# Graph network on one core: a third of the block copies in the send stage, gates over stacked heads, and the last section of the last stage peeled

## The chip, the cores and the metric

The kernel runs on one core of a Trainium2 chip. The metric is the device time of one execution in microseconds (us); the median of three runs of the kernel before is 2893.03 us (2890.74 to 2899.70).

## The reference

3125 nodes with 32 features, 50000 edges sorted by destination, three attributes per edge. What is computed:

```python
h = relu(layernorm(x))
# layer 0: attention with 4 heads, then a GRU cell
feat = (h @ W_gat).reshape(N, 4, 32)
e = leaky_relu(el[src] + er[dst], 0.2)           # per head
ee = exp(e - segment_max(e, dst)[dst])
agg = segment_sum(feat[src] * ee / segment_sum(ee, dst)[dst], dst)
gi = agg.reshape(N, 128) @ W_ih.T + b_ih ; gh = h @ W_hh.T + b_hh
r, z = sigmoid(...); n = tanh(i_n + r * h_n); x = x + elu((1 - z) * n + z * h)
# layer 1: three spline convolutions (basis of 5 x 5 x 5 = 125 knots)
h = elu(spline_conv(ones, edges, attr, 64 features))
h = elu(spline_conv(h, edges, attr, 64 -> 64))
t = elu(h @ w3 + b3) @ w4 + b4
x = x + spline_conv(relu(layernorm(x)), edges, clip(attr + t[col] - t[row], 0, 1), 32 -> 32)
```

## The kernel before

Nodes stand in 25 chunks (`NC`) of 126 (`CN`), which are 21 blocks (`BPC`) of 6 nodes. A section is 128 x 21 edge slots of one chunk; here each of both orders of the edges has 25 sections. Every engine runs its own program of loops over sections. `link` makes VectorE wait for the operation that it has just issued. Semaphores between engines count sections, groups (three of 7 blocks, `NGR`) or blocks.

The stages, each one block of the program, follow each other:

1. *Sort* (`build_sort`): ranks of the edges, scatter into `edges`, tables of sections (`sect_count`, `starts`, `walk`).
2. *Send* (`build_send`): per section of 17 x 128 edges SyncE loads `slot` (L947), VectorE makes one-hots and the basis, TensorE and ScalarE make `load`, and GpSimd scatters it with 17 indirect DMAs (L1010). VectorE fills `load` again only when the scatters of the section before have landed. One buffer of `slot`: the next load waits for `slot_used`. SyncE also copies sections 0 and 1 of the other order into `slots` (`pad_blocks`, L838), between its slot loads 1, 2 and 3: for each section it reads the chunk, the layer and 21 block starts into registers and issues 21 copies of 4 KB from DRAM to DRAM.
3. *Middle* (`build_mid`): the 64-feature convolution. SyncE's loop (L1355 to L1363) is: wait until the copies of section s have landed (L1348), wait for `slot_used`, load the slots of s (L1331), copy the blocks of s + 1. GpSimd gathers 21 times 128 rows (L1384), each group once ScalarE has made its index (L1395) and VectorE has mixed the group's rows of the section before. ScalarE waits for the next section's slots before it makes the index, and only behind that does it copy the PSUM banks of the section at hand (L1434). VectorE begins a section with `mid_node` (L1221). Beside it, the first 13 sections find the maxima of attention, and the other 12 weigh the messages (`section_and_sums`), which are summed in `gacc`, [33, 25, 504], with the four heads innermost.
4. *Nodes* (`build_nodes`): a network over quarters of 4 chunks (`average`, `elu2`, `bias3`, `elu3` on VectorE, three products on TensorE), and between its steps the gates: per chunk 4 products on TensorE (L1830), a maximum and a reciprocal of 4 columns (`share`), a scaling on ScalarE and 3 multiply-adds of 96 columns (`gates_out`, L1894). Then the GRU cell and the layer norm over all chunks, starting at L1969.
5. *Last* (`build_last`): the 32-feature convolution over sections; afterwards 25 products turn `acc` (L2156), VectorE scales and adds (L2239, L2242), and two DMAs write the output.

## Time and profile before

| what | us |
|---|---|
| median of the runs | 2893.03 |
| profiled execution / its span | 2902.19 / 2900.4 |
| PE, DVE, ACT, POOL busy | 1587.6, 1768.9, 597.0, 1920.1 |
| send stage | 671 to 1256 |
| middle stage | 1256 to 2066 |
| node stage | 2066 to 2190 |
| last stage | 2190 to 2900 |

The busy times are means over stages with different limits, and no engine is busy for more than 66% of the span. POOL is GpSimd, whose 1867 indirect DMAs are nearly all of its time; DVE is VectorE, ACT ScalarE, PE TensorE, SP SyncE. "SPq" rows are DMA issues of SyncE's queue; register reads and waits are not listed, so they show as time between rows.

### The profile page before, as it was taken

What the parts mean: (1) busy time and instruction counts of PE and PEld (TensorE: products, weight loads), DVE (VectorE), ACT (ScalarE), POOL (GpSimd) and SP (SyncE); (2) the same over time, 40 slices, a digit from 0 to 9 for tenths busy, and PEclk for the clock granted to TensorE, in tenths of its full rate; (3) what the DMA queues carried; (4) which work ended last, traced back from release to release, by engine and by line L of the source; (5) the groups of instructions that cost most, each with busy time, mean ns of one, the idle gap of its engine ahead of it and who ended that gap; (6) DMA issues with size and microseconds to landing.
All of it is one profiled execution on the core that took longest, in us unless ns stands there. A gap on an engine that the chain in (4) does not pass through costs nothing. (4 is left out here: it accounts for less than half of the span.)

```text
span 2900.4 us, 50351 instructions
## 1 busy us (share of the span) xinstructions
PE 1587.6 (55%) x13294; PEld 1290.2 (44%) x13294; DVE 1768.9 (61%) x5870; ACT 597.0 (21%) x1584; POOL 1920.1 (66%) x1908
## 2 busy tenths in 40 slices
PE   5400000145566655637877879888773555555555
PEld 5300000034555545525555556655553544455444
DVE  6897677713444444457786767776365666666664
ACT  1000000011111111113323333333121222222222
POOL 0177777775777777777776766766005777777774
PEclk9999999998777777768988988998656767777777
DMA  4733222101000000022222222222101111111111
GB/s 135 241 104 103 84 69 67 35 3 43 18 17 17 17 16 16 16 53 52 59 58 49 62 52 48 51 61 48 31 1 20 18 18 17 18 18 17 18 18 15
DMA packets 194793, 130.99 MB, mean 45 GB/s; under 512 B 136213, under 2 KB 169892, under 8 KB 194534
## 3 DMA queue, kind: packets, MB, share of 16 engines
q1 hardware_dynamic: 127502, 71.60, 9.4%
q0 software_dynamic: 59744, 36.22, 8.1%
q10 hardware_dynamic: 7476, 22.46, 2.4%
q14 instruction: 54, 0.43, 0.1%
q8 instruction: 17, 0.28, 0.0%
HBM read 102.39 MB, written 30.61 MB: 46 GB/s over the span
## 5 line engine op out<-in xcount | busy, mean ns | idle before, releaser
L2070 POOL DMA_INDIRECT last_rows<-node,next_index x525 | 517.0, 985 | 284.5 <-issue 281.4
L1384 POOL DMA_INDIRECT mid_rows<-h1rows,next_index x525 | 544.9, 1038 | 210.3 <-issue 154.4
L476 POOL DMA_INDIRECT edges<-rec,srow x392 | 401.0, 1023 | 256.0 <-issue 128.2
L1010 POOL DMA_INDIRECT drows<-load,posd x425 | 439.5, 1034 | 142.1 <-issue 120.3
L2132 PE MATMUL last_bank<-last_mixed,last_bas 128*125 128x192 f32 x1050 | 304.2, 468 | 317.0 <-DVEq L2210 317.0
L1464 PE MATMUL mid_bank<-mid_mixed,mid_bas 128*125 128x384 f32 x1050 | 407.5, 547 | 102.2 <-ACT mid_sums L1434 52.5
L2132 PEld LDWEIGHTS last_bank<-last_mixed,last_bas 128*125 128x125 f32 x1050 | 272.3, 283 | 339.3 <-issue 312.8
L1464 PEld LDWEIGHTS mid_bank<-mid_mixed,mid_bas 128*125 128x125 f32 x1050 | 217.5, 213 | 266.7 <-ACT mid_sums L1434 72.0
L1434 ACT COPY mid_sums<-mid_bank 125x384 f32<-125x384 f32 x525 | 253.5, 490 | 168.0 <-PE mid_bank L1464 165.0
L1248 DVE TENSOR_TENSOR mid_mixed<-mid_oh,mid_rows 128x384 f32<-128x384 f32 x525 | 252.6, 552 | 37.6 <-DMA mid_rows<-h1rows,next_index 37.5
L2100 ACT COPY last_sums<-last_bank 125x192 f32<-125x192 f32 x525 | 170.2, 324 | 484.0 <-PE last_bank L2132 482.0
L533 PE MATMUL sort_bank<-pg_hi,hist 75*128 75x7 bf16 x784 | 43.7, 168 | 392.8 <-DVEq L719 392.8
L1081 PE MATMUL send_bank<-oh,bas 128*126 128x126 f32 x850 | 151.3, 361 | 173.8 <-DVE bas L1158 173.8
L1081 PEld LDWEIGHTS send_bank<-oh,bas 128*126 128x126 f32 x850 | 147.3, 276 | 176.2 <-issue 176.2
L533 PEld LDWEIGHTS sort_bank<-pg_hi,hist 75*128 75x128 bf16 x784 | 42.5, 104 | 393.9 <-DVEq L719 393.9
L596 DVE SCALAR_TENSOR_TENSOR blkrow<-blkrow,blk_g,ltri 128x128 f16<-128x128 f16 x728 | 201.0, 353 | 0.9
L1475 PE MATMUL mid_bank<-mid_sums,w 125*64 125x126 f32 x3200 | 177.9, 272 | 7.5 <-ACT mid_sums L1434 7.5
L1475 PEld LDWEIGHTS mid_bank<-mid_sums,w 125*64 125x64 f32 x3200 | 172.0, 137 | 15.5 <-ACT mid_sums L1434 15.5
L1143 DVE COPY load<-slot 128x6 f32<-128x6 f32 (+1 forms) x75 | 13.0, 173 | 213.4 <-DMA drows<-load,posd 213.4
L1248 DVE TENSOR_TENSOR last_mixed<-last_oh,last_rows 128x384 f32<-128x384 f32 (+1 forms) x300 | 132.3, 503 | 2.6
L1064 PE MATMUL send_bank<-ident,oh 128*126 128x128 f32 x425 | 74.2, 304 | 81.9 <-DVE oh L1129 76.3
L2200 DVE TENSOR_TENSOR last_pos<-moved,last_rows 128x21 f32<-128x21 f32 x75 | 14.9, 199 | 155.1 <-DMA last_rows<-node,next_index 155.1
(341 smaller groups left out, 2485.0 us busy)
## 6 DMA issues: line engine op xcount, KB each, us to landing
blkrow<-key_rows SPq DMA_DIRECT2D x28, 896.0 KB
drow<-drows ACTq DMA_DIRECT2D x26, 798.0 KB
lorow<-key_rows SPq DMA_DIRECT2D x28, 525.0 KB
drows<-empty_d SPq DMA_DIRECT2D x1, 10773.0 KB, 63.2
slots<-edges SPq DMA_DIRECT2D x546, 4.0 KB
mid_rows<-h1rows,next_index POOLq DMA_INDIRECT x525
last_rows<-node,next_index POOLq DMA_INDIRECT x525, 2.4
drows<-load,posd POOLq DMA_INDIRECT x425, 2.2
```

What stands on the lines that cost most here:

```text
L476: nc.gpsimd.indirect_dma_start(edges_dram[:, :], bass.IndirectOffsetOnAxis(ap=srow[h][:, t:t + 1], axis=0), rec[h][:, t, :], None, bounds_ ...
L596: return nc.vector.scalar_tensor_tensor(row, row, block, ltri[:, :], ALU.is_equal, ALU.mult, accum_out=in_tile[k][:, t:t + 1])
L1010: nc.gpsimd.indirect_dma_start(drows_dram[:, :], bass.IndirectOffsetOnAxis(ap=posd[g][:, b:b + 1], axis=0), load[g][:, b, :], None, bounds ...
L1081: last = nc.tensor.matmul(bank[5][0:K + 1, 0:CN], bas[:, t, :], oh[:, t, :], start=(t == 0), stop=(t == DT - 1))
L1248: last = nc.vector.tensor_tensor(t.mixed[g][:, b:b + n, :, :], t.oh[:, g * GB + b:g * GB + b + n, :].unsqueeze(3).to_broadcast([P, n, NB, ...
L1384: nc.gpsimd.indirect_dma_start(rows[g][:, b, :], None, h1_dram[:, :], bass.IndirectOffsetOnAxis(ap=t.index[g][:, b:b + 1], axis=0)).then_i ...
L1434: nc.scalar.copy(t.sums[:, :, b * NB:(b + 1) * NB], bank[b % 3][0:K, 0:NB * HID].rearrange("k (n f) -> k f n", n=NB)).then_inc(sum_set, 1)
L1464: nc.tensor.matmul(bank[b % 3][0:K, 0:NB * HID], t.bas[g][:, b - g * GB, :], t.mixed[g][:, b - g * GB, :, :].rearrange("p j f -> p (j f)") ...
L1475: last = nc.tensor.matmul(bank[3][at:at + HID, 0:CN], k.w[0:K, i, :], t.sums[:, i, :], start=(i < 2), stop=(i >= HID - 2))
L2070: nc.gpsimd.indirect_dma_start(rows[g][:, b, :], None, node3_dram[:, :], bass.IndirectOffsetOnAxis(ap=t.index[g][:, b:b + 1], axis=0)).the ...
L2100: nc.scalar.copy(t.sums[:, :, b * NB:(b + 1) * NB], bank[b % 3][0:K, 0:NB * FEAT].rearrange("k (n f) -> k f n", n=NB)).then_inc(sum_set, 1)
L2132: nc.tensor.matmul(bank[b % 3][0:K, 0:NB * FEAT], t.bas[g][:, b - g * GB, :], t.mixed[g][:, b - g * GB, :, :].rearrange("p j f -> p (j f)" ...
```

## The change

- *Copies.* The middle stage copies blocks 0 to 13 (`MID_BLOCKS`) of sections 3 and up. The send stage copies section 2 whole, ahead of its loop, and in the loop, behind each slot load, blocks 14 to 20 of section s; one more lap, for section 25, stands behind the loop.
- *Gates.* `masked` and `gacc` hold heads outside of nodes. In the node stage ScalarE sends the sums row to DRAM, and loads it back over the 32 rows of each head (`den`), puts the heads below each other (`num`, 128 rows) and the weights likewise (`wst`). VectorE divides in two pieces (12 and 13 chunks) after rounds 3 and 5 of the network; TensorE makes one product per chunk, ScalarE copies four chunks at a time.
- *Last section.* TensorE's and VectorE's loops end one section early; the last one is written out, with 19 of the turning products behind its group 1. The output leaves in three DMAs. Two counts are added in the sort stage.

```diff
@@ -33,6 +33,7 @@
...
+MID_BLOCKS = 14
...
@@ -662,6 +663,8 @@
...
+            link(nc.vector.tensor_scalar(scount[:, 5:6], scount[:, 0:1], -1.0, None, ALU.add))
+            link(nc.vector.tensor_scalar(scount[:, 6:7], scount[:, 0:1], -2.0, None, ALU.add))
...
@@ -828,13 +831,13 @@
...
-def pad_blocks(nc, sp, k, s, edges_dram, slots_dram, copied):
+def pad_blocks(nc, sp, k, s, edges_dram, slots_dram, copied, b0=0, b1=BPC):
...
-        k.starts[0:1, bass.ds(c * BPC, BPC)], engines=[sp.engine], min_val=0, max_val=MAXD * DROWS)
-    for b, first in enumerate(firsts):
+        k.starts[0:1, bass.ds(c * BPC + b0, b1 - b0)], engines=[sp.engine], min_val=0, max_val=MAXD * DROWS)
+    for b, first in enumerate(firsts, b0):
@@ -949,6 +952,7 @@
...
+            padded_sections = sp.value_load(k.sect_count[0:1, 0:1], min_val=NC, max_val=MAXSEC - 2)
@@ -973,10 +977,25 @@
...
+            def pad_late(s):
+                pad_blocks(nc, sp, k, s, edges_dram, slots_dram, copied, MID_BLOCKS, BPC)
+            def padded_late(s):
+                sp.wait_ge(copied, s * ((BPC - MID_BLOCKS) * 16) + 3 * MID_BLOCKS * 16)
+                sp.nop(nofuse=True)
+            pad_blocks(nc, sp, k, 2, edges_dram, slots_dram, copied)
             with sp.Fori(3, sections) as s:
...
+                padded_late(s)
+                pad_late(s)
+            with sp.Fori(sections, padded_sections + 1) as s:
+                padded_late(s)
+                pad_late(s)
+                padded_late(s + 1)
@@ -1280,7 +1299,7 @@
...
-            "p (b j q) -> p b j q", j=NB, q=HEADS)
+            "p (b q j) -> p b q j", j=NB, q=HEADS)
@@ -1341,15 +1360,14 @@
...
             def pad(s):
-                pad_blocks(nc, sp, k, s, edges_dram, slots_dram, copied)
+                pad_blocks(nc, sp, k, s, edges_dram, slots_dram, copied, 0, MID_BLOCKS)
             def padded(s):
-                sp.wait_ge(copied, s * (BPC * 16))
+                sp.wait_ge(copied, s * (MID_BLOCKS * 16))
...
-            sp.sem_inc(copied, BPC * 16)
+            sp.sem_inc(copied, 2 * MID_BLOCKS * 16)
...
-            pad(2)
...
             with sp.Fori(2, pairs) as s:
@@ -1362,9 +1380,7 @@
...
-            sp.wait_ge(copied, sections * (BPC * 16))
-            sp.nop(nofuse=True)
+            padded(sections)
...
@@ -1633,16 +1649,18 @@
...
-                    masked[:, :, :, :], ohd[:, :, :].unsqueeze(3).to_broadcast([P, B2, NB, HEADS]),
-                    wexp[:, :, :].unsqueeze(2).to_broadcast([P, B2, NB, HEADS]), ALU.mult))
+                    masked[:, :, :, :], ohd[:, :, :].unsqueeze(2).to_broadcast([P, B2, HEADS, NB]),
+                    wexp[:, :, :].unsqueeze(3).to_broadcast([P, B2, HEADS, NB]), ALU.mult))
...
             def add_sums(i, link):
...
-                    sl = gacc[:, bass.ds(chunk(1, i * 2 + (h - 2)), 1), :].rearrange("f c w -> f (c w)")
-                    link(nc.vector.tensor_tensor(sl, sl, bank[6 + h][0:FEAT + 1, 0:BPC * NB * HEADS], ALU.add))
+                    sl = gacc[:, bass.ds(chunk(1, i * 2 + (h - 2)), 1), :].rearrange(
+                        "f c (q b j) -> f (c q) b j", q=HEADS, j=NB)
+                    link(nc.vector.tensor_tensor(sl, sl, bank[6 + h][0:FEAT + 1, 0:BPC * NB * HEADS].rearrange(
+                        "f (b q j) -> f q b j", q=HEADS, j=NB), ALU.add))
             def section_and_maxima(s, first):
...
@@ -1791,15 +1811,27 @@
...
-            def first_head(c):
-                act.wait_ge(rden_set, c + 1)
-                nc.scalar.mul(gi[:, c, :], gate_bank[c % NGATE][0:CN, 0:G3], rden[:, c % NGATE, 0:1]).then_inc(head_set, 1)
+            def gates_out(q):
+                act.wait_ge(gi_done, q + 1)
+                n = width(q) // CN
+                nc.scalar.copy(gi[:, 4 * q:4 * q + n, :].rearrange("n c g -> n (c g)"),
+                               gate_bank[q % 3][0:CN, 0:n * G3]).then_inc(gi_out, 1)
+            act.dma_start(den_dram[:, :].rearrange("(o h) (c n) -> o c h n", o=1, n=CN),
+                          gacc[FEAT:FEAT + 1, :, :].rearrange("o c (h n) -> o c h n", n=CN)).then_inc(heads_in, 16)
+            act.wait_ge(heads_in, 16)
+            for h in range(HEADS):
+                act.dma_start(den[h * FEAT:(h + 1) * FEAT, :, :].rearrange("f c n -> f (c n)"),
+                              den_dram[h:h + 1, :].to_broadcast([FEAT, NC * CN])).then_inc(heads_in, 16)
+            for h in range(HEADS):
+                act.dma_start(num[h * FEAT:(h + 1) * FEAT, :, :],
+                              gacc[0:FEAT, :, h * CN:(h + 1) * CN]).then_inc(heads_in, 16)
+            for h in range(HEADS):
+                act.dma_start(wst[h * FEAT:(h + 1) * FEAT, :], k.wc[0:FEAT, h, 0:G3]).then_inc(heads_in, 16)
...
-            first_head(0)
-            first_head(1)
             for q in range(NQ):
@@ -1807,13 +1839,13 @@
...
-                first_head(2 * q + 2)
-                first_head(2 * q + 3)
+                if q >= FIRST_GATES:
+                    gates_out(q - FIRST_GATES)
...
-            for c in range(2 * NQ + 2, NC):
-                first_head(c)
+            for q in range(NQ - FIRST_GATES, NQ):
+                gates_out(q)
@@ -1822,14 +1854,14 @@
...
         def _(pe):
-            def gates(c):
-                if c >= NGATE:
-                    pe.wait_ge(gi_out, c - (NGATE - 1))
-                for h in range(HEADS):
-                    last = nc.tensor.matmul(
-                        gate_bank[c % NGATE][0:CN, h * HW:(h + 1) * HW],
-                        gacc[:, c, :].rearrange("f (n h) -> f n h", h=HEADS)[:, :, h], k.wc[:, h, :], start=True, stop=True)
+            def gates(q):
+                pe.wait_ge(num_set, 1 if 4 * q + width(q) // CN <= SPLIT else 2)
+                if q >= 3:
+                    pe.wait_ge(gi_out, q - 2)
+                for c in range(width(q) // CN):
+                    last = nc.tensor.matmul(gate_bank[q % 3][0:CN, c * G3:(c + 1) * G3],
+                                            num[:, 4 * q + c, :], wst[:, :], start=True, stop=True)
...
             def add_halves(q):
@@ -1858,42 +1890,30 @@
...
-            gates(0)
-            gates(1)
-            gates(2)
             for q in range(NQ):
-                gates(2 * q + 3)
...
-                gates(2 * q + 4)
+                if q >= FIRST_GATES:
+                    gates(q - FIRST_GATES)
...
-            gates(2 * NQ + 3)
...
-            for c in range(2 * NQ + 4, NC):
-                gates(c)
+            for q in range(NQ - FIRST_GATES, NQ):
+                gates(q)
...
         def _(dve):
...
-            def share(c):
-                ps = gate_bank[c % NGATE][0:CN, 0:HEADS * HW].rearrange("n (h g) -> n h g", h=HEADS)
-                dve.wait_ge(gi_done, c + 1)
-                link(nc.vector.tensor_scalar(rden[:, c % NGATE, :], ps[:, :, G3:HW].rearrange("n h o -> n (h o)"), 1e-30,
-                                             None, ALU.max))
-                link(nc.vector.reciprocal(rden[:, c % NGATE, :], rden[:, c % NGATE, :]))
-                dve.sem_inc(rden_set, 1)
-            def gates_out(c):
-                dve.wait_ge(head_set, c + 1)
-                for h in range(1, HEADS):
-                    link(nc.vector.scalar_tensor_tensor(gi[:, c, :], gate_bank[c % NGATE][0:CN, h * HW:h * HW + G3],
-                                                        rden[:, c % NGATE, h:h + 1], gi[:, c, :], ALU.mult, ALU.add))
-                dve.sem_inc(gi_out, 1)
+            def normalise(piece):
+                c0, c1 = ((0, SPLIT), (SPLIT, NC))[piece]
+                if piece == 0:
+                    dve.wait_ge(heads_in, (1 + 3 * HEADS) * 16)
+                link(nc.vector.tensor_scalar(den[:, c0:c1, :], den[:, c0:c1, :], 1e-30, None, ALU.max))
+                link(nc.vector.reciprocal(den[:, c0:c1, :], den[:, c0:c1, :]))
+                nc.vector.tensor_tensor(num[:, c0:c1, :], num[:, c0:c1, :], den[:, c0:c1, :], ALU.mult).then_inc(num_set, 1)
@@ -1933,29 +1953,19 @@
...
-            share(0)
-            share(1)
-            gates_out(0)
-            share(2)
-            gates_out(1)
             for q in range(NQ):
...
-                share(2 * q + 3)
-                gates_out(2 * q + 2)
...
-                share(2 * q + 4)
-                gates_out(2 * q + 3)
...
-            share(2 * NQ + 3)
-            gates_out(2 * NQ + 2)
+                if q == FIRST_GATES - 1:
+                    normalise(0)
+                if q == FIRST_GATES + 1:
+                    normalise(1)
...
-            for c in range(2 * NQ + 3, NC):
-                if c + 1 < NC:
-                    share(c + 1)
-                gates_out(c)
+            dve.wait_ge(gi_out, NQ)
             def elu(v, e, i):
@@ -2050,11 +2060,13 @@
...
-            sp.wait_ge(result_set, 2)
-            sp.dma_start(out_dram[0:(NC - 1) * CN, :].rearrange("(c p) f -> p c f", p=CN), res[:, 0:NC - 1, :])\
-              .then_inc(result_out, 16)
+            for n, (c0, c1) in enumerate(((0, 16), (16, NC - 1))):
+                sp.wait_ge(result_set, 2 * n + 2)
+                sp.dma_start(out_dram[c0 * CN:c1 * CN, :].rearrange("(c p) f -> p c f", p=CN), res[:, c0:c1, :])\
+                  .then_inc(result_out, 16)
+            sp.wait_ge(result_set, 5)
...
-            sp.wait_ge(result_out, 32)
+            sp.wait_ge(result_out, 48)
...
         def _(pool):
@@ -2123,12 +2135,20 @@
...
-            def section(s, first):
+            early = pe.value_load(k.sect_count[0:1, 5:6], min_val=NC - 1, max_val=MAXSEC - 3)
+            prior = pe.value_load(k.sect_count[0:1, 6:7], min_val=NC - 2, max_val=MAXSEC - 4)
+            def turn_out(c):
+                tile, at = (bank[5], 0) if c == NC - 1 else (bank[6 + c // 16], c % 16 * FEAT)
+                return nc.tensor.matmul(tile[0:CN, at:at + FEAT], acc[:, c, :], k.stack4[:, :], start=True, stop=True)
+            def section(s, first, final=False):
...
-                            pe.wait_ge(sum_set, s * BPC + (b - 2))
+                            pe.wait_ge(sum_set, prior * BPC + (BPC + b - 2) if final else s * BPC + (b - 2))
@@ -2136,6 +2156,13 @@
...
+                    if g == 1 and final:
+                        pe.wait_ge(result_set, 1)
+                        for c in range(16):
+                            last = turn_out(c)
+                        last.then_inc(turned, 1)
+                        for c in range(16, 19):
+                            turn_out(c)
@@ -2148,15 +2175,15 @@
...
-            with pe.Fori(1, sections) as s:
+            with pe.Fori(1, early) as s:
...
-            pe.wait_ge(result_set, 1)
-            for c in range(NC):
-                last = nc.tensor.matmul(bank[6 + c // 16][0:CN, c % 16 * FEAT:(c % 16 + 1) * FEAT], acc[:, c, :],
-                                        k.stack4[:, :], start=True, stop=True)
-                if c in (15, NC - 1):
-                    last.then_inc(turned, 1)
+            section(early, False, final=True)
+            for c in range(19, NC - 1):
+                last = turn_out(c)
+            last.then_inc(turned, 1)
+            pe.wait_ge(result_set, 3)
+            turn_out(NC - 1).then_inc(turned, 1)
...
         def _(dve):
@@ -2182,8 +2209,11 @@
...
-            def section(s, first):
-                link, count = links(dve, last_step, s * LAST_STEPS)
+            early = dve.value_load(k.sect_count[0:1, 5:6], min_val=NC - 1, max_val=MAXSEC - 3)
+            prior = dve.value_load(k.sect_count[0:1, 6:7], min_val=NC - 2, max_val=MAXSEC - 4)
+            def section(s, first, final=False):
+                link, count = links(dve, last_step, early * LAST_STEPS if final else s * LAST_STEPS)
@@ -2204,7 +2234,7 @@
...
-                        dve.wait_ge(sum_done, s * BPC - (NGR - 1 - g) * GB)
+                        dve.wait_ge(sum_done, prior * BPC + (g + 1) * GB if final else s * BPC - (NGR - 1 - g) * GB)
@@ -2213,8 +2243,10 @@
...
-                            link(add_out(s - 1))
+                            link(add_out(prior if final else s - 1))
...
+                            if final:
+                                dve.sem_inc(result_set, 1)
@@ -2226,21 +2258,27 @@
...
-            with dve.Fori(1, sections) as s:
+            with dve.Fori(1, early) as s:
...
+            section(early, False, final=True)
+            def finish(n, tile, c0, c1):
+                dve.wait_ge(turned, n)
+                part = res[:, c0:c1, :]
+                link(nc.vector.tensor_tensor(
+                    part, tile[0:CN, 0:(c1 - c0) * FEAT].rearrange("n (c f) -> n c f", f=FEAT),
+                    k.inv_deg[:, c0:c1].unsqueeze(2).to_broadcast([CN, c1 - c0, FEAT]), ALU.mult))
+                link(nc.vector.tensor_tensor(part, part, k.x1[:, c0:c1, :], ALU.add))
+                dve.sem_inc(result_set, 1)
+            finish(1, bank[6], 0, 16)
...
-            for h, (c0, c1) in enumerate(((0, 16), (16, NC))):
-                dve.wait_ge(turned, h + 1)
-                part = res[:, c0:c1, :]
-                link(nc.vector.tensor_tensor(
-                    part, bank[6 + h][0:CN, 0:(c1 - c0) * FEAT].rearrange("n (c f) -> n c f", f=FEAT),
-                    k.inv_deg[:, c0:c1].unsqueeze(2).to_broadcast([CN, c1 - c0, FEAT]), ALU.mult))
-                link(nc.vector.tensor_tensor(part, part, k.x1[:, c0:c1, :], ALU.add))
-            dve.sem_inc(result_set, 1)
+            finish(2, bank[7], 16, NC - 1)
+            finish(3, bank[5], NC - 1, NC)
...
```

## Rows read from the trace of the kernel before

**Rows 1.** Lines view, whole span: group | busy us, mean ns | idle before, its releasers.

```profile
L1384 POOL DMA_INDIRECT mid_rows<-h1rows,next_index x525 | 544.9, 1038 | 210.3 <-issue 154.4 <-ACT next_index L1395 55.6 <-DVEq L1569 0.3
...
L1010 POOL DMA_INDIRECT drows<-load,posd x425 | 439.5, 1034 | 142.1 <-issue 120.3 <-DVE posd L1144 13.2 <-ACT load L1035 8.5
```

**Rows 2.** Timeline of SyncE's queue, middle stage, 1360 to 1400: start, duration, instruction.

```profile
1365.12 0.34 SPq L1331 DMA_DIRECT2D next_slot<-slots  x1
1377.06 17.56 SPq L838 DMA_DIRECT2D slots<-edges  x21
1397.22 0.34 SPq L1331 DMA_DIRECT2D next_slot<-slots  x1
```

**Rows 3.** Waits, 1300 to 1660: who waited for whom, us, times, longest.

```profile
ACT next_index L1395 <- DMA next_slot<-slots: 120.2, 10, 16.2
```

**Rows 4.** Timeline of VectorE, starts of middle sections 3, 8, 13, 14, 19, 20, 24.

```profile
1362.64 0.19 DVE L1221 TENSOR_TENSOR mid_node<-next_slot,secbase 128x21 f32<-128x21 f32 x1 [0.70 <-issue]
...
1502.81 0.19 DVE L1221 TENSOR_TENSOR mid_node<-next_slot,secbase 128x21 f32<-128x21 f32 x1 [0.69 <-DVE m_el L1607]
...
1657.39 0.19 DVE L1221 TENSOR_TENSOR mid_node<-next_slot,secbase 128x21 f32<-128x21 f32 x1 [0.24 <-DVE er_m L1694]
...
1685.64 0.19 DVE L1221 TENSOR_TENSOR mid_node<-next_slot,secbase 128x21 f32<-128x21 f32 x1 [0.43 <-DVE masked_el L1635]
...
1845.37 0.19 DVE L1221 TENSOR_TENSOR mid_node<-next_slot,secbase 128x21 f32<-128x21 f32 x1 [0.74 <-DVE masked_el L1635]
...
1874.97 0.19 DVE L1221 TENSOR_TENSOR mid_node<-next_slot,secbase 128x21 f32<-128x21 f32 x1 [0.74 <-DVE masked_el L1635]
...
2000.41 0.19 DVE L1221 TENSOR_TENSOR mid_node<-next_slot,secbase 128x21 f32<-128x21 f32 x1 [0.74 <-DVE masked_el L1635]
```

**Rows 5.** Timelines of SyncE, VectorE, ScalarE and GpSimd, send stage, about section 3.

```profile
722.42 14.71 SPq L838 DMA_DIRECT2D slots<-edges  x21
...
739.38 467.54 SPq L947 DMA_DIRECT2D slot<-edges  x22
...
741.68 0.18 DVE L1126 TENSOR_TENSOR node<-slot,secbase 128x17 f32<-128x17 f32 x1 [8.36 <-DMA slot<-edges]
...
748.58 0.34 ACT L1035 COPY load<-send_bank 128x222 f32<-128x222 f32 x1 [0.98 <-PE send_bank L1073]
...
730.79 0.97 POOL L1010 DMA_INDIRECT drows<-load,posd  x1 [0.30 <-issue]
...
753.47 1.01 POOL L1010 DMA_INDIRECT drows<-load,posd  x1 [0.30 <-issue]
```

**Rows 6.** Lines view, then timelines of TensorE and VectorE, node stage (one: send).

```profile
L1894 DVE SCALAR_TENSOR_TENSOR n_gi<-n_bank,n_rden,n_gi 126x96 f32<-126x96 f32 x75 | 23.8, 318 | 7.1 <-ACT n_gi L1797 1.8 <-DVE n_rden L1887 0.5
...
2109.88 1.94 PE L1848 MATMUL n_bank<-n_v,w 64*64 64x504 f32 x2 [0.62 <-DVE n_v L1916]
...
2113.62 2.17 PE L1830 MATMUL n_bank<-wc,gacc 33*126 33x97 f32 x8
...
2115.58 1.75 PE L1855 MATMUL n_bank<-w,n_y 64*126 64x3 f32 x8
...
2071.98 0.18 DVE L1887 RECIPROCAL n_rden<-n_rden 126x4 f32<-126x4 f32 x1
...
1234.99 0.32 DVE L1186 RECIPROCAL inv_deg<-inv_deg 126x25 f32<-126x25 f32 x1
...
2161.76 1.83 DVE L1969 TENSOR_TENSOR n_gi<-n_gi,gh 126x1600 f32<-126x1600 f32 x1
```

**Rows 7.** Windows view, 2070 to 2075: busy per engine, TensorE clock, DMA share, GB/s.

```profile
2070.00:2075.00 5.00, 5.00 (x23) 5.00 (x23) 1.65 (x6) 0.00 (x0) 0.00 (x0) 0.50 0.64 147
```

**Rows 8.** Timelines of TensorE and SyncE, end of the last stage.

```profile
2884.82 8.70 PE L2156 MATMUL last_bank<-stack,acc 128*126 128x32 f32 x50 [1.29 <-DVEq L2235]
...
2894.67 0.42 SPq L2054 DMA_DIRECT2D out_dram<-last_res  x1
2895.14 2.45 SPq L2056 DMA_DIRECT2D out_dram<-last_res  x1
```

21 lines of the change are left out of this document (12 added, 9 removed).

## The prediction

> **What bounds the kernel now.** I read the profile in the order in which the three edits act: first the middle convolution, then the send stage, the node stage and the end.
>
> In the middle stage SyncE does two jobs per section: it loads the slots of the next section and copies 21 blocks into the slots of the one after. Its timeline [rows 2] shows one lap. The slot load is issued at 1365.12. The next thing is the first copy at 1377.06: 11.6 us after the load, in which nothing is issued, and in which the queue reads 23 registers (chunk, layer, 21 block starts; some 0.50 us each). The 21 copies take 17.56 (0.84 each), and 2.6 later, when they have landed, the next load goes out at 1397.22. A lap is 32.1 us. In the wait view of 1300 to 1660 ScalarE stands 120.2 us, ten times, for the slot load to land [rows 3]: its index copies, and behind them its copies of the PSUM banks, wait, and TensorE with them. So SyncE sets the pace once the early slack is used up.
>
> What would set it otherwise is seen where SyncE is not late. VectorE begins a section with `mid_node` [rows 4]. Section 3 begins at 1362.64 and section 8 at 1502.81: 28.03 us each. That is GpSimd's own rate: 525 gathers of 1.038 us with 0.30 between them are 28.1 per section of 21 [rows 1]. Sections 8 to 13 take 154.6 us, 30.9 each. In the second half (sections 14 to 24) ten take 314.8, or 31.48 each, but section 19 to 20 of them (1845.37 to 1874.97) takes 29.60. In that one I followed VectorE through its timeline: it goes from one linked operation to the next with gaps of no more than 1.0 us, so 29.6 is its own serial length.
>
> The send stage is bound by GpSimd: 17 scatters of 1.034 with 0.30 between, 22.7 per section [rows 1]. The last convolution is bound by GpSimd too and no edit touches its rate.
>
> **The change, part by part.**
>
> *Middle stage.* 14 blocks of 21 remain. A lap of SyncE becomes 0.34 + 16 x 0.50 + 14 x 0.84 + 2.6 = 22.7 us. That is 5.3 below GpSimd's 28.0, so SyncE leaves the path and has that much cover. Next late in the first half is GpSimd at 28.03: five sections (8 to 13) take 140.2 and not 154.6. On VectorE three operations for `er_m` stand before section 13; they are hidden while GpSimd leads, so -14. Section 13 to 14 is 28.25 already: 0. Next late in the second half is VectorE at 29.6: 314.8 - 296.0 = -18.8. The last load (section 25's, which ScalarE waits for in section 24) is late by the same 31.5 - 29.6: -1.9. Sum -34.7. Bounds: if VectorE could run at GpSimd's 28.0 it would be -50, if the second half keeps its 31.5 it is -14. The new order of `masked` (heads outside of nodes) leaves element count and output runs alike, and the two `gacc` additions per pair read PSUM in runs of 6. No row here has that pattern; a penalty of 0.2 us each would be +5 over 24, none is 0. I take 0, as the element count is the same.
>
> *Send stage.* Section 2's copies move from the middle stage, where they were not on the path, to just ahead of the loop that loads slots. SyncE's copies for section 1 run from 722.42 for 14.71 (0.70 each), and 2.2 later slot load 3 goes out at 739.38 [rows 5]. Now 23 register reads (11.5) and 21 copies (14.7) come between: the load goes out 26.3 us later. Section 3 then starts on VectorE at 768.0 instead of 741.68, and ScalarE's first `load` ends at 775.2 instead of 748.92. GpSimd, which before started the section's scatters at 753.47, had 4.5 us to spare. So it stands still for 26.3 - 4.5 = 21.8 us, and as it is the bound here nothing wins that back: +21.8. Later laps cost nothing: 9 register reads and 7 copies are 4.5 + 4.9 us, with landing about 12 of a 22.7 us section, and they stand behind the section's slot load. Cover left: 10 us. The last lap and its two waits lie beside the last section. Bounds: +18 (if the register reads overlap the landing) to +27 (no slack). Copies beside scatters may slow these: the same kind of instruction takes 1.038 us in the middle stage and 1.01 or 0.97 in the send stage's rows; 374 scatters by 0.00 to 0.07 is 0 to +26. I take 0, as section 2 ran beside copies from 730.79 to 753.47, 22.7 us, which is the mean.
>
> *Node stage.* It begins at 2066, and the gates are finished when VectorE adds `gh` at 2161.76 [rows 6]. Before, VectorE has 25 x (0.16 + 0.18 + 3 x 0.318) for the gates, and a round of the network takes 10 us since all are in one order. After, that work is gone and a round is TensorE's: 1.94 + 1.94 + 1.75 = 5.6 us. The first exponential waits for ScalarE's 13 DMA issues (about 0.4 each, behind 3 us for the sums' row to land): some 2 us later than before, so the first product is at about 2081, and four rounds with their VectorE ends bring it to 2099.6. There `normalise(0)` stands in VectorE's order. A reciprocal of 25 columns takes 0.32 and of 4 takes 0.18, so 6.55 ns a column: 12 chunks (1512 columns) are 10.0, 13 chunks (1638) 10.9. With the maximum (0.95, 1.0) and the product (1600 columns: 1.83, so 1.7 and 1.9) the two pieces take 12.8 and 13.8. Between them two rounds, 11. After them the rest: last round 3.6, four groups of gates at 2.16 less the short one, 7, and the last copy 0.5, sum 11 to 13. 2099.6 + 12.8 + 11 + 13.8 + 13.4 = 2150.6: -11.1. Nothing hides behind the reciprocals, they are 21 us of the path. Data: heads (3.2 MB), `inv_row`, slots and weights make 4.4 MB; at the 147 GB/s of this stage's first 5 us [rows 7], in which the engines were 0.64 busy, that is 30 us from 2070, at full use 19: landed between 2089 and 2100, just ahead of the wait. Bounds -16 (TensorE at its higher clock) to +5 (data 15 us late).
>
> The Trainium skill, "VectorE: DVE Perf Modes", section "First, the fixed hardware budget", says that a reciprocal is an iterated divide with a repeat count of 8. Eight ordinary columns would be 8.3 ns, where the two rows give 6.55; the trace agrees on the kind (six times an ordinary column), not on the size. By the page the stage would be 5.6 us longer.
>
> *End.* 25 products of 2 passes take 8.70 us, 0.348 each, after the last sum [rows 8]. Now 19 stand in the last section, 6.6 us between the sums of group 1 and of group 2, whose rows GpSimd brings 7 x 1.3 us apart: at most +0.5. Behind the last product come 5 (1.74, beside the last sum) and 1 (0.35); VectorE's two short pieces end about 1.3 after the first. The last DMA, now at 2895.14, goes out at about 2887: -8. Bounds -9.5 to -3 (first run of the peeled code).
>
> *Sort.* Two more linked operations of 0.2: +0.4. Registers for the two new counts: 0.5 each beside waits for DMA.
>
> Sum: -34.7 + 21.8 - 11.1 - 8.0 + 0.4 = -31.6. The profiled execution took 2902.2 (span 2900.4 and 1.8 around it), which becomes 2870.6. The median of the runs lies 9.2 below it; I carry the difference over: 2893.0 - 31.6 = 2861.4.
>
> **Rivals.**
> 1. The second half does not speed up, since VectorE's order then waits for TensorE. For: every pair adds 84 small products and two transposes to TensorE's section. Against: section 19 ran at 29.6. It costs 18.8 + 1.9: 2882.
> 2. The reciprocal goes at 8 ordinary columns of 1.04 ns ((1.83 - 0.16) / 1600) and not at 6.55 ns: 1.8 more for 3150 columns, +5.6, 2867. For: two short rows, 21 columns apart, carry a length 75 times as great. Against: 6.55 is measured. This is what the rule of the page named above would do.
> 3. The heads' 504-byte pieces halve the rate of 147 GB/s on their 1.6 MB: landing 11 us late, VectorE waits at `normalise(0)`: 2872. Each us beyond costs one.
> 4. On the other side: the copies in the send stage slow every scatter they run beside. With 374 scatters the change loses all from 0.084 us each; at 0.12 it is +45 and 2906. For: its landings and the copies' share the DMA engines for 21 sections. Against: section 2.
> 5. The change doesn't do what it says: the slot load is late for its own landing, not for the copies. Then the middle stage keeps its time and the sum is +3: 2896. Against: rows 2, with no gap between landing and load.
>
> **Numbers.** Forecast 0.62 (own range 2850 to 2874), rival 1 0.12, rival 2 0.09, rival 3 0.09, rival 4 0.05, rival 5 0.03. The range of 8 in 10: 2847 to 2880; it takes in the first three rivals nearly whole. 0.3% (8.7 us) is what a measurement of this kernel can tell from no change. Faster 0.91, same 0.04, slower 0.05.
>
> **What would show it.** SyncE: laps with a wait for `slot_used`, 14 copies, no waits of ScalarE for slots. `mid_node` at 28.0 and 29.6 apart. GpSimd: one gap of 22 us in front of the fourth send section, and 22.7 per section after. Two RECIPROCALs of 10 and 11 us; `gh` added 85 us after the stage's start. TensorE: 12 passes after the last sum. I am wrong if the gap is absent, if scatters slow down, or if sections of the second half stay above 30.5.

## The result, and the profile after

The changed kernel takes 2873.84 us (2873.01 to 2876.78) against 2893.03 before (five runs each, those of before 2888.78 to 2899.70): a ratio of 0.9931, 95% interval 0.9921 to 0.9942, 19.2 us less. The forecast was 2861.4, range 2847 to 2880: faster and inside the range, 12.4 us above the forecast. Its profiled execution took 2873.84 (span 2872.1) and is its median; that of before lay 9.2 above its own.

By stage, cut at SyncE's DMA issues (first slot load of the send stage; store of `h1rows`; first `next_slot` load of the middle; `inv_row` load; store of `node`), from the two timelines. The 15.6 us between the store of `h1rows` and that `next_slot` load, the same in both, stand in no row:

| stage | before | after | difference | forecast |
|---|---|---|---|---|
| sort | 671.34 | 668.04 | -3.3 | +0.4 |
| send | 572.36 | 593.13 | +20.8 | +21.8 |
| middle | 806.68 | 769.44 | -37.2 | -34.7 |
| node | 116.97 | 118.83 | +1.9 | -11.1 |
| last | 717.41 | 707.06 | -10.4 | -8.0 |

Four of the five lie within 3.7 us of the forecast; the node stage is 13.0 off.

*Send.* SyncE's timeline of the changed kernel (start, length, line, transfer, count), against [rows 5]:

```profile
718.08 42.32 SPq L841 DMA_DIRECT2D slots<-edges  x42
760.78 0.36 SPq L950 DMA_DIRECT2D slot<-edges  x1
```

42 copies stand in one run, those of sections 1 and 2, and slot load 3 goes out at 760.78 where it went out at 739.38. GpSimd's waits from 660 to 1290 (engine, line, waited for: us in total, times, longest) show what that costs:

```profile
POOL drows L1029 <- ACT load L1054: 45.4, 31, 23.0
```

One wait of 23.0 for `load`. The time from the start of one section of scatters to that of the next is 44.4 across it, and 22.6 on average in the others, as before the change, so the copies of the later laps cost nothing and slow no scatter.

*Middle.* ScalarE's waits from 1300 to 1660, SyncE's timeline of two laps, its waits from 1360 to 2000, and `mid_node` at the start of sections 8, 13, 14 and 24:

```profile
ACT next_index L1411 <- DMA next_slot<-slots: 47.5, 11, 5.1
```
```profile
1360.80 11.57 SPq L841 DMA_DIRECT2D slots<-edges  x14
1381.17 0.34 SPq L1350 DMA_DIRECT2D next_slot<-slots  x1
1389.90 11.54 SPq L841 DMA_DIRECT2D slots<-edges  x14
1409.72 0.34 SPq L1350 DMA_DIRECT2D next_slot<-slots  x1
```
```profile
SPq L1356 <- DVEq L1575: 154.0, 22, 9.2
```
```profile
1520.10 0.19 DVE L1240 TENSOR_TENSOR mid_node<-next_slot,secbase 128x21 f32<-128x21 f32 x1 [0.84 <-DVE m_el L1623]
1661.05 0.19 DVE L1240 TENSOR_TENSOR mid_node<-next_slot,secbase 128x21 f32<-128x21 f32 x1 [0.24 <-DVE er_m L1712]
1687.38 0.19 DVE L1240 TENSOR_TENSOR mid_node<-next_slot,secbase 128x21 f32<-128x21 f32 x1 [0.43 <-DVE masked_el L1651]
1986.36 0.19 DVE L1240 TENSOR_TENSOR mid_node<-next_slot,secbase 128x21 f32<-128x21 f32 x1 [0.74 <-DVE masked_el L1651]
```

The 120.2 us of [rows 3] are 47.5, the longest wait 5.1 and not 16.2. Between the end of the copies (1372.37) and the next load (1381.17) lie 8.8 us, of which landing took 2.6 before [rows 2]: SyncE now waits for `slot_used` (L1356), 22 times and 154.0 us in all. Against [rows 4], sections 8 to 13 take 140.9 (154.6 before, forecast 140.2), 14 to 24 take 299.0 (314.8, forecast 296.0), and from section 24 to the end of the stage 59.8 (65.6).

*Node stage.* It begins at 2046.2. ScalarE's timeline of its first 30 us, then VectorE's, and last ScalarE's first exponential before the change:

```profile
2046.22 1.38 ACTq L1821 DMA_DIRECT2D head_sums<-gacc  x1
2050.19 1.79 ACTq L1825 DMA_DIRECT2D n_den<-head_sums  x4
2052.02 19.38 ACTq L1828 DMA_DIRECT2D n_num<-gacc  x4
2071.43 4.41 ACTq L1831 DMA_DIRECT2D n_wst<-wc  x4
2075.88 0.41 ACT L831 COPY next_index<-next_slot 128x7 uint32<-128x7 uint32 x3 [39.54 <-DMA n_wst<-wc]
2076.19 0.62 ACT L1837 ACTIVATE n_e<-n_e 64x504 f32<-64x504 f32 x1
```
```profile
2076.91 0.68 DVE L1936 SCALAR_TENSOR_TENSOR n_v<-n_e,n_v 64x504 f32<-64x504 f32 x1 [25.00 <-ACT n_e L1837]
2097.07 9.60 DVE L1915 RECIPROCAL n_den<-n_den 128x1512 f32<-128x1512 f32 x1
2120.06 10.39 DVE L1915 RECIPROCAL n_den<-n_den 128x1638 f32<-128x1638 f32 x1
2143.82 1.83 DVE L1979 TENSOR_TENSOR n_gi<-n_gi,gh 126x1600 f32<-126x1600 f32 x1 [7.24 <-ACT n_gi L1818]
```
```profile
2075.86 0.61 ACT L1805 ACTIVATE n_e<-n_e 64x504 f32<-64x504 f32 x1
```

Four DMA issues hold ScalarE 19.38 us. The first exponential comes 30.0 us after the stage's start, where it came at 9.8 before, and VectorE stands 25.0 us for it. The DMA engines are busy all the while (the stretch's length, busy times of PE, PEld, DVE, ACT and POOL, granted clock, DMA share, GB/s):

```profile
2051.00:2071.00 20.00, 0.00 (x0) 0.00 (x0) 0.88 (x3) 0.00 (x0) 0.00 (x0) 0.50 1.03 184
...
2076.00:2096.00 20.00, 17.85 (x32) 5.84 (x32) 14.34 (x26) 5.17 (x11) 0.00 (x0) 0.50 0.04 6
```

*End.* TensorE's and SyncE's last rows, against [rows 8]:

```profile
2865.95 1.78 PE L2144 MATMUL last_bank<-stack,acc 128*126 128x32 f32 x12
```
```profile
2868.89 0.28 SPq L2068 DMA_DIRECT2D out_dram<-last_res  x1
```

12 passes and not 50 stand behind the section's last product: 1.78 us in place of 8.70. Ten of them run beside the last sum (`acc`, at 2866.92), and only two behind it.

### The profile page after: what moved, and what is told of

Same layout as the page of the kernel before. It is cut to its first block and busy times, and to the rows that moved or that the text cites. A ratio compares the mean times of both kernels' runs of the same rounds, so it can differ in the third digit from the quotient of the medians.

```text
span 2872.1 us, 50204 instructions
## 1 busy us (share of the span) xinstructions
PE 1530.0 (53%) x13144; PEld 1246.9 (43%) x13144; DVE 1760.8 (61%) x5755; ACT 594.2 (21%) x1566; POOL 1912.9 (67%) x1908
## 5 line engine op out<-in xcount | busy, mean ns | idle before, releaser
L2152 PE MATMUL last_bank<-last_mixed,last_bas 128*125 128x192 f32 x1050 | 306.3, 470 | 309.5 <-DVEq L2240 309.5
L1480 PE MATMUL mid_bank<-mid_mixed,mid_bas 128*125 128x384 f32 x1050 | 383.4, 524 | 61.5 <-DVEq L1585 57.3
L1480 PEld LDWEIGHTS mid_bank<-mid_mixed,mid_bas 128*125 128x125 f32 x1050 | 210.1, 205 | 212.7 <-DVEq L1585 60.4
```

Source lines behind the costliest of these rows:

```text
L1480: nc.tensor.matmul(bank[b % 3][0:K, 0:NB * HID], t.bas[g][:, b - g * GB, :], t.mixed[g][:, b - g * GB, :, :].rearrange("p j f -> p (j f)") ...
L2152: nc.tensor.matmul(bank[b % 3][0:K, 0:NB * FEAT], t.bas[g][:, b - g * GB, :], t.mixed[g][:, b - g * GB, :, :].rearrange("p j f -> p (j f)" ...
```

## The experiments

Times are medians; the ratio is to the kernel before, run on the same chip. Stages are cut as in the table above.

**1. The kernel before, unchanged.**

> The kernel before, unchanged, profiled a second time. Its first profile took 2902.2 against a median of 2893.0, the profile of the changed kernel 2873.8 and that is its median; so the two profiles differ by 28.3 and the medians by 19.2. Theory A: single executions of the kernel before scatter by some 10 us because SyncE's laps in the middle stage, which bound it, scatter (sort, node and last stage do not); then this profile's time lies anywhere from 2889 to 2900, and its middle stage (806.7 in the first profile) differs from the first by about the same amount as its time, within 2 us. Theory B: a profile costs this kernel 9 us more than a plain run; then this one takes 2902 again with stages within 2 us of the first.

Measured: 2895.85, ratio 1.0006 (0.9996 to 1.0015); the profiled execution took 2896.8. The middle stage took 802.7 and not 806.7, the sort stage 671.5, send 573.4, node 116.9, last 716.0. Theory A holds: 5.4 us less time than the first profile, 4.0 of them in the middle stage. The same program reads 2.6 us above the other runs of itself here, so a single comparison of this size says little below 3 us.

**2 to 4. One edit each.**

> The kernel before with only the change of the block copies (14 of 21 in the middle stage, 7 and all of section 2 in the send stage). My sum: middle -37, send +21, so -16 in stages of the profile. If the three edits are independent, as I hold, the send stage reads 593 us and the middle 770 here too, and node and last stage stay at 117 and 717. Rival: the second half's -19 needs the new order of heads in masked and gacc (it could have been what VectorE gained); then the middle stage reads about 789 and the kernel stays within 3 us of the one before.

> The kernel before with only the gates over stacked heads (the node stage and the order of heads in masked and gacc). From the two profiles I expect +2 in the node stage (119 and not 117), where I had forecast -11, and 0 in the middle stage, which SyncE still bounds. Rival 1: the node stage's loss came from another edit (its start is later or earlier against transfers of the middle stage); then it reads 106 here. Rival 2: the order of masked and gacc slows VectorE; then the middle stage reads 808 to 812.

> The kernel before with only the last section of the last stage peeled and three output transfers. Forecast -8; the profiles say -10.3 (the last stage 707 and not 717). Rival: part of that was the earlier arrival of the last stage's first gathers after the changed node stage; then it is -8 here and the last stage reads 709. Sort, send, middle and node stage stay as before.

| kernel | median | ratio (interval) | send | middle | node | last |
|---|---|---|---|---|---|---|
| before again | 2895.85 | 1.0006 (0.9996 to 1.0015) | 573.4 | 802.7 | 116.9 | 716.0 |
| copies only | 2883.19 | 0.9965 (0.9954 to 0.9976) | 594.4 | 768.6 | 117.0 | 718.8 |
| gates only | 2897.86 | 1.0015 (1.0005 to 1.0024) | 571.8 | 801.4 | 118.0 | 716.5 |
| last section only | 2886.24 | 0.9975 (0.9965 to 0.9985) | 570.3 | 803.7 | 116.9 | 706.8 |

Each edit moves its own stages, and by what the pair of profiles says. The medians add up less well: against 2893.22, the kernel before in this comparison, the three edits give -10.0, +4.6 and -7.0, together -12.4, where the whole change gave -19.2; against the 2895.85 of run 1, the same program as before, they give -20.3. Which of the two is the right base, no run settles. The middle stage gains without the new order of `masked` (768.6), which costs nothing either (801.4). The gates alone make the kernel no faster; their 2897.86 lies 4.6 above the kernel before and 2.0 above its second reading in run 1. Here too four issues take 18.84 us and the first exponential comes at 29.1. The middle stage with 21 blocks took 806.7, 802.7, 801.4 and 803.7 in four profiles; the first, on which the forecast rests, is the longest.

**5. The numerators' transfers on SyncE's queue.**

```diff
@@ nodes, sync, after the load of k.slot
+            for h in range(HEADS):
+                sp.dma_start(num[h * FEAT:(h + 1) * FEAT, :, :],
+                              gacc[0:FEAT, :, h * CN:(h + 1) * CN]).then_inc(w_in, 16)
@@ nodes, scalar
-            for h in range(HEADS):
-                act.dma_start(num[h * FEAT:(h + 1) * FEAT, :, :],
-                              gacc[0:FEAT, :, h * CN:(h + 1) * CN]).then_inc(heads_in, 16)
```

> The changed kernel with the four transfers of the heads' numerators issued from SyncE's queue (idle there) in place of ScalarE's. In the changed kernel they hold ScalarE 19.4 us, and the first exponential starts 30.0 us after the stage's start, where it started 9.8 after it before the change. Theory A: only the issuing blocks; the numbers themselves would have landed in time. Then ScalarE is free some 15 us earlier, the first exponential starts 11 to 16 us after the start, and the node stage takes 118.8 - 15 = 104 (102 to 108); kernel 2859. Theory B: the DMA engines, full between 6 and 25 us after the start, hold everything back, the slot load that ScalarE's index copies wait for too; then the exponential moves by less than 5 us and the stage stays above 113.

Measured: 2856.50, ratio 0.9875 (0.9858 to 0.9891); node stage 106.1. ScalarE's and SyncE's timelines (the stage begins at 2043.8):

```profile
2047.78 1.89 ACTq L1828 DMA_DIRECT2D n_den<-head_sums  x4
2049.71 3.00 ACTq L1831 DMA_DIRECT2D n_wst<-wc  x4
2060.66 0.41 ACT L831 COPY next_index<-next_slot 128x7 uint32<-128x7 uint32 x3 [26.74 <-DMA next_slot<-slots]
2060.97 0.62 ACT L1837 ACTIVATE n_e<-n_e 64x504 f32<-64x504 f32 x1
...
2048.93 12.46 SPq L1795 DMA_DIRECT2D n_num<-gacc  x4
```

The stage is 12.8 us shorter, of the 15 expected (the median falls by 17.3; 3.0 of the rest are in the last stage). Theory A holds for the issuing: ScalarE is free at 2052.7. Behind it stands what theory B named: the three index copies wait until 2060.66 for a slot load issued at 2048.3, 12 us for what took 5 before, with the DMA engines at a share of 0.97 to 1.06 meanwhile. So both were right on one part each. Until `normalise(0)` at 2080.9 all heads had landed: VectorE did not wait there.

**6. The same four transfers first on ScalarE's queue.**

```diff
@@ nodes, scalar: the loop over num moved to here
+            for h in range(HEADS):
+                act.dma_start(num[h * FEAT:(h + 1) * FEAT, :, :],
+                              gacc[0:FEAT, :, h * CN:(h + 1) * CN]).then_inc(w_in, 16)
             act.dma_start(den_dram[:, :].rearrange("(o h) (c n) -> o c h n", o=1, n=CN),
```

> The changed kernel with the same four transfers still on ScalarE's queue, but ahead of the sums' row and its four copies, when the DMA engines are nearly idle. It asks why one issue takes 4.8 us. Theory A: the issue itself costs that (each covers 32 partitions of 25 runs of 504 bytes, 800 pieces); then the four take 19 us again, the sums' row leaves at 19, and the first exponential comes some 30 us after the start or later: node stage 119 to 122. Theory B: the queue was full of the 6,300-element rows of the four copies of the sums; then the four issues ahead of them take under 6 us, what follows is held up in their place, or nothing is, and the stage takes 119 or down to 106.

Measured: 2862.32, ratio 0.9904 (0.9887 to 0.9921); node stage 110.5. ScalarE's timeline, then SyncE's:

```profile
2043.49 5.95 ACTq L1822 DMA_DIRECT2D n_num<-gacc  x4
2049.46 2.52 ACTq L1824 DMA_DIRECT2D head_sums<-gacc  x1
2060.69 1.77 ACTq L1828 DMA_DIRECT2D n_den<-head_sums  x4
2062.50 2.53 ACTq L1831 DMA_DIRECT2D n_wst<-wc  x4
2065.39 0.62 ACT L1837 ACTIVATE n_e<-n_e 64x504 f32<-64x504 f32 x1
```
```profile
2049.61 1.99 SPq L1794 DMA_DIRECT2D w<-in_L_gnn_conv_w_dram  x1
```

The same four issues take 5.95 us and not 19.38: most of the 19.38 is not the transfer's own, but comes of what is on its way when it is issued. Nor is it only the issuing engine's own queue: SyncE's load of the weights takes 1.99 us with the numerators under way on ScalarE's queue, and 0.37 in the changed kernel, where it was issued before them. What holds the issue up on its way to the 16 engines, the profile does not show. The four copies of the sums, as many bytes in runs of 12600 bytes (3150 elements, not the 6,300 named above) and not of 504, take 1.77 to 1.89 us to issue in all three kernels; how much of the difference is the number of pieces, no run separates. What gives back part of the gain is the row of sums, whose landing takes 8.7 us behind the numerators and 2.6 ahead of them.

The Trainium skill, "DMA: Bandwidth & Descriptors", section "Issuing engines are not separate DMA queues", says that issuing on several engines saves only the time it takes to initiate a DMA, "which is usually small relative to the DMA itself". The first half is near what run 5 shows: in 20 us with a DMA share above 1 the engines moved 194 GB/s with the numerators on SyncE's queue (2049 to 2069), and 184 in the changed kernel (2051 to 2071). As for the second, the initiating was not small here: 19.4 us on an engine with work to do, of the 32 in which all transfers landed, was the largest error of this case.

**7. Section 2's copies in three lots.**

```diff
@@ send, sync
-            pad_blocks(nc, sp, k, 2, edges_dram, slots_dram, copied)
-            with sp.Fori(3, sections) as s:
+            for n in range(3):
+                sp.wait_ge(slot_used, n + 3)
+                load_slots(n + 3)
+                sp.wait_ge(copied, (2 * BPC + n * 14) * 16)
+                pad_blocks(nc, sp, k, 2, edges_dram, slots_dram, copied, n * 7, n * 7 + 7)
+                pad_late(n + 3)
+            with sp.Fori(6, sections) as s:
```

> The changed kernel with section 2's 21 copies in the send stage split into three lots of 7, one behind each of the slot loads 3, 4 and 5, in place of all of them ahead of load 3. If the stall of GpSimd in front of the fourth section (44.4 us and not 22.7) is the whole cost of the send stage, it goes: a lap is then 0.3 + 18 register reads of 0.5 + 14 copies of 0.7 + 2.2 = 21.5 us, inside the 22.7 of a section. Send stage 593.1 - 21.5 = 572 (571 to 575), kernel 2852. Rival: three laps of 21.5 us use up the 4.5 us of slack that a slot load has, or the copies slow the scatters; then part of it comes back and the stage takes 577 to 585.

Measured: 2849.74, ratio 0.9854 (0.9837 to 0.9870); send stage 571.6. SyncE's timeline:

```profile
717.88 14.65 SPq L841 DMA_DIRECT2D slots<-edges  x21
734.11 0.34 SPq L950 DMA_DIRECT2D slot<-edges  x1
739.52 14.31 SPq L841 DMA_DIRECT2D slots<-edges  x14
753.88 0.59 SPq L950 DMA_DIRECT2D slot<-edges  x1
760.09 14.65 SPq L841 DMA_DIRECT2D slots<-edges  x14
774.78 0.59 SPq L950 DMA_DIRECT2D slot<-edges  x1
```

Slot load 3 is early again and the laps with 14 copies take 19.8 and 20.9 us, less than the 22.7 of a section. GpSimd's 45.4 us of waits for `load` are 23.7. The send stage's +21 was the place of section 2's 21 copies, not their number.

**8. 20 blocks per section in the middle stage.** `MID_BLOCKS = 20` in place of 14.

> The changed kernel with 20 blocks per section in the middle stage and one in the send stage, in place of 14 and 7. It tests the model of SyncE's lap: 0.34 + 22 x 0.50 + 20 x 0.84 + 2.6 = 30.7 us, which is above GpSimd's 28.0 and VectorE's 29.6. Then sections 8 to 13 take 30.7 each (5 x 2.7 = +13 on the middle stage) and those of the second half 30.7 instead of 29.6 (+8 to +11): middle stage 769 + 22 = 791, send stage unchanged at 593; kernel 2896. Rival: what counts is not the lap's length but something that the 14 copies cured in another way (DMA traffic beside the gathers); then it grows in proportion to the copies, 6 of 7 of the 35 us: middle stage 799.

Measured: 2881.26, ratio 0.9965 (0.9952 to 0.9977); middle stage 777.7, not 791, send 593.6. SyncE's timeline, and ScalarE's waits from 1300 to 1660:

```profile
1599.59 16.75 SPq L841 DMA_DIRECT2D slots<-edges  x20
1618.49 0.34 SPq L1350 DMA_DIRECT2D next_slot<-slots  x1
1629.84 16.76 SPq L841 DMA_DIRECT2D slots<-edges  x20
1648.50 0.34 SPq L1350 DMA_DIRECT2D next_slot<-slots  x1
```
```profile
ACT next_index L1411 <- DMA next_slot<-slots: 113.1, 11, 14.6
```

Most laps are 29.3 to 30.7, near the 30.7 of the model; two of the first half are shorter (27.1 and 27.4). What the expectation left out besides is the lead, the time from the issue of a section's slot load to its `mid_node`. In the kernel before it falls from 26.0 at section 4 to 13.8 at section 8, and then stays at 10.5 to 13.8; here it falls from 27.4 at section 4 to 12.4 only at section 11; in the changed kernel it stays between 25.1 and 29.4 from section 3 on. So sections 8 to 13 take 141.9, nearly as in the changed kernel. Section 13 to 14 then takes 28.2 against 26.3, and the second half 302.6 against 299.0, near ten of SyncE's laps of 30.1 on average; the other 2.8 of the 8.3 us lie before section 8, in sections 8 to 13 and behind section 24, about 1 in each. Against the rival that all depends on the number of copies: six of seven blocks given back cost 8.3 us of some 34, and not 29. And a warning on the view: the 113.1 us of waiting look like the 120.2 of [rows 3], yet little is late in that stretch. ScalarE's wait for slots is idle time of an engine that has it to spare, until it goes past that spare. The total does not tell the two apart, and whether the longest wait does (14.6 against 16.2), these two kernels do not show.

**9. Both cures, and the index copies later.** Runs 5 and 7 together, and:

```diff
@@ nodes, scalar
-            act.wait_ge(first_in, 16)
-            first_indices(nc, k)
             for q in range(NQ):
...
+                if q == 2:
+                    act.wait_ge(first_in, 16)
+                    first_indices(nc, k)
```

> The changed kernel with both cures together: section 2's copies in three lots (send stage 571.6 and not 593.1), the numerators' transfers on SyncE's queue, and besides ScalarE's three index copies, which waited for the slot load to land until 17 us after the stage's start, behind the third exponential of the network. If the cures are independent: send 571.6; the first exponential now starts as soon as VectorE has its operand, some 6 us after the stage's start; the heads' data, complete at about 25 us, are not late for a normalisation that starts at about 28; node stage 106 - 10 = 96. Kernel 2856.5 - 21.5 - 10 = 2825 (2822 to 2830). Rival: the data are late for the earlier start, then the node stage stays at 101 to 106 and the kernel at 2830 to 2835.

Measured: 2829.81, ratio 0.9791 (0.9773 to 0.9809); send 570.7, node stage 99.1. The first exponential starts 8.5 us after the stage's start, 2.5 later than expected, since the eight issues left on ScalarE still take 4.5 of it, and `normalise(0)` waits 1.7 us for a load of weights issued behind the numerators. The two are 4.2 us; the stage is 3.1 above the 96 expected.

**10. Reciprocals before the spreading.**

```diff
@@ nodes, sync: the sums' row, read as 126 x 100, divided, written back, then spread
+            sp.wait_ge(heads_in, 16)
+            sp.dma_start(rs[:, :, :], den_dram[:, :].rearrange("h (p m) -> p h m", p=CN)).then_inc(heads_in, 16)
...
+            sp.wait_ge(num_set, 1)
+            sp.dma_start(den_dram[:, :].rearrange("h (p m) -> p h m", p=CN), rs[:, :, :]).then_inc(heads_in, 16)
+            sp.wait_ge(heads_in, 48)
...
@@ nodes, vector, behind average(0)
+            dve.wait_ge(heads_in, 32)
+            link(nc.vector.tensor_scalar(rs[:, :, :], rs[:, :, :], 1e-30, None, ALU.max))
+            link(nc.vector.reciprocal(rs[:, :, :], rs[:, :, :]))
+            dve.sem_inc(num_set, 1)
@@ nodes, vector, normalise
-                link(nc.vector.tensor_scalar(den[:, c0:c1, :], den[:, c0:c1, :], 1e-30, None, ALU.max))
-                link(nc.vector.reciprocal(den[:, c0:c1, :], den[:, c0:c1, :]))
```

> As the last one, but the reciprocals are taken of the sums' row before it is spread over 32 partitions (126 x 100 elements: about 0.8 us at 6.3 ns a column) and not after (20 us for 3150 columns), and the numerators go back to ScalarE's queue, ahead of everything, where their issue took 6 us. Theory A, which is my prediction's: the two long reciprocals are on the path, nothing hides behind them. Then 20 more us go: node stage 76 to 80, kernel 2805. Theory B: what ends last is then TensorE's order, whose gates stand behind the network's rounds, or the second pass of the sums' row through memory (write, read, write, spread: some 12 us of landings ahead of 4 transfers of 0.4 MB); then the stage takes 84 to 92.

Measured: 2815.94, ratio 0.9738 (0.9720 to 0.9756); node stage 83.9. VectorE's timeline:

```profile
2044.88 0.21 DVE L1968 TENSOR_SCALAR n_rs<-n_rs 126x100 f32<-126x100 f32 x1 [10.31 <-DMA n_rs<-head_sums]
2045.12 0.78 DVE L1969 RECIPROCAL n_rs<-n_rs 126x100 f32<-126x100 f32 x1
```

The numerators' issues stand first on ScalarE's queue again, and the weights' on SyncE's. 0.78 us do the work of 19.99, and 15.2 us go from the stage, which stays 3.9 above the 80 of theory A. Theory B has its share: VectorE stands 10.3 us for a row that lands 17 us after the start, though the first exponential is long done (at 8 after it). That is the wait's place in the order, not the row's lateness.

**11. The same, with the wait after the second round.** The four lines on VectorE moved from behind `average(0)` to behind `bias3(1)`.

> As the kernel with the early reciprocals, but VectorE waits for the sums' row only after the network's second round and not before its first exponential, where it stood 10.3 us for it. The row lands 17 us after the stage's start, the second round ends at about 16, so the wait is nearly nothing; the spread sums then land some 10 us later, at 27 to 30, when the first normalisation (at 28) wants them. Node stage 83.9 - 10.3 = 74 if they are in time, up to 78 if not; kernel 2806 (2803 to 2811).

Measured: 2808.84, ratio 0.9720 (0.9698 to 0.9742); node stage 78.8. VectorE's timeline:

```profile
2036.74 0.68 DVE L1938 TENSOR_TENSOR n_v<-n_bank,inv_row 64x504 f32<-64x504 f32 x1 [2.23 <-DMA inv_row<-inv_deg_dram]
...
2039.55 0.20 DVE L1976 TENSOR_SCALAR n_rs<-n_rs 126x100 f32<-126x100 f32 x1
...
2054.67 1.73 DVE L1927 TENSOR_TENSOR n_num<-n_num,n_den 128x1512 f32<-128x1512 f32 x1 [4.03 <-DMA n_den<-head_sums]
```

The row is there when asked for, and the stage is 0.8 above the 78 expected for late sums, as it now waits for landings: 2.2 us for the second part of `inv_row` and 4.0 for the spread sums. This is the fastest version: 65 us below the changed kernel and 84 below the one before.

**12. The changed kernel, unchanged.**

> The changed kernel unchanged, profiled a second time, as a measure of how far stages scatter from profile to profile. In its first profile the last stage read 707.1, in the profiles of the four variants that leave that stage alone 703.1 to 704.6. If that is scatter of single executions, this profile reads 703 to 707 with send 593, middle 767 to 771, node 118 to 119; if the variants' last stage is really shorter (their node stage or slots end otherwise), it reads 707 again. Time 2872 to 2875.

Measured: 2872.99, ratio 0.9936 (0.9915 to 0.9957); send 592.2, middle 770.9, node 117.8, last 705.9, sort 668.4. Stages of the changed kernel repeat within 1.5 us. The sort stage is 667 to 669 in every kernel that has all three edits, and 669.6 to 671.5 in the five others; only two linked operations were added to it, and why it is 2 us shorter stays open, as does the last stage's 703.1 to 704.6 in the variants of runs 5 to 9.

## Why the prediction came out as it did

- *Middle stage, first half: right.* 140.9 against 140.2; GpSimd's 28.0 took over where SyncE's lap had been.
- *Middle stage, second half: right in mechanism, its base too long.* 299.0 against 296.0. Rival 1 (no gain there) is refuted; but three sections (15 to 17) take 30.5 to 30.6 and not 29.6, which is the 3 us. In run 5 only one of them does. What adds 1.0 us to some of them was not tried. The 314.8 that I subtracted from is the longest of four profiles: in runs 1, 3 and 4 sections 14 to 24 take 309.5, 308.7 and 311.9, so that the usual gain there is 10 to 13 us and not 18.8. The stage's tail behind the start of section 24 is 5.8 shorter, where I had put 1.9 for the last load; it is as short in run 2 (60.0), so it comes with the copies, but no run separates the load's part.
- *Send stage: right*, +20.8 against +21.8, with its mechanism: one gap (22.6 + 21.8), no slower scatter, later laps free. That the gap's 21.8 is met to the tenth is luck. VectorE's section 3 begins 36.3 us behind GpSimd's first scatter of section 2 (762.76 and 726.43), and 10.9 before [rows 5]: a delay of 25.4 and not 26.3, as load 3 now goes out 0.4 behind the last copy, where it had stood 2.2 behind it. The spare was then 3.6 and not 4.5: GpSimd had followed the first `load` by 0.9 us at its soonest (769.97 to 770.85), which the sum left out. Run 7 shows it from the other side. Rival 4, the one on the other side of no change, is refuted by the 22.6 us of the other sections.
- *Node stage: wrong, +1.9 against -11.1.* The step that failed is "some 2 us later than before", from 13 ScalarE issues at about 0.4. The real figures: 1.38 + 1.79 + 19.38 + 4.41 = 27.0 us of issuing, and 20 us later than before. The 0.4 came from issues made while the DMA engines had little to do; I reckoned with the transfers' landing under a full load, and not with their issuing under it. `normalise(0)` then started at 49.9 after the stage's start and not at 33.6. What came behind it was shorter than reckoned, 47.7 us and not 51.0, so that `gh` was added at 97.6 and not at 84.6. Part of that is a sum that doesn't come out: the rest behind the second piece was put at 13.4, where its terms (3.6, 7 and 0.5) make 11.1; it took 11.5. Runs 5 and 6 show the cause: the same bytes, issued elsewhere or earlier, give back 12.8 and 8.3.
- *Data: inside the bound.* They were to land between 2089 and 2100 on the old clock, 23 to 34 after the stage's start. They moved at 184 GB/s from 2051 to 2071, and from 2078, 32 after the start, the DMA engines were idle (share 0.01). Rival 3 (504-byte pieces halve the rate of 147) is refuted by that rate and that end. That VectorE waited for no head says less, as `normalise(0)` came at 49.9 and would have hidden landings 11 us late.
- *Reciprocals: right.* 9.60 and 10.39 us against 10.0 and 10.9, 6.3 ns a column. Rival 2 is refuted. That little hides behind them is shown by runs 10 and 11, which move the numerators' and the weights' issues too: without their 20.0 us the stage fell by 15.2, with a new wait of 10.3 inside, and by 20.3 with that wait moved. The Trainium skill ("VectorE: DVE Perf Modes", section "First, the fixed hardware budget") gives the reciprocal a repeat count of 8. If a repeat took as long as an ordinary column, that would be 8.3 ns, an estimate; the trace has six ordinary columns of 1.04 ns.
- *End: right in mechanism, 2 us short.* -10.4 (-9.9 in run 4 against the mean of the first and the second profile of before). 6.9 is TensorE's, as forecast; the rest I sized too small: from its last product to the end there were 6.9 us, and there are 4.4 now that VectorE and the last DMA have one chunk left.
- *Rival 5 (the change doesn't do what it says): refuted* by the laps above.
- *The carry-over of 9.2: wrong in part.* I took the profile's distance to the median as common to both kernels. Run 1 shows 4.0 of it in the middle stage, where four profiles of the same SyncE loop scatter over 5.3 us. The two profiles of the changed kernel lie 1.5 apart there, but the scatter did not go with the bound: the nine profiles whose middle stage copies 14 blocks (the changed kernel twice and runs 2, 5, 6, 7, 9, 10 and 11) read 766.8 to 773.3. The changed kernel's profile equals its median. So the profiles differ by 28.3 and the medians by 19.2. Where the other 5 us of the first profile went is not settled.

The miss of 12.4 is then: +13.0 from the node stage, +9.2 from the carry-over, and -9.6 from the stages that gave more in this pair of profiles than forecast (sort -3.7, middle -2.5, last -2.4, send -1.0); the rest is rounding. The 9.2 and the middle stage's gain are partly one thing: a first profile that was long in the middle stage made both larger.
